# Scores of the first attention as three products of high and low parts

### What does this kernel compute?

```python
q = (latent @ wq.T).reshape(B, S_q, H, D)        # B=2, S_q=64, H=16, D=64, latent = layernorm(x)
k = (inputs @ wk.T).reshape(B, S_kv, HK, D)      # S_kv=1024, HK=4 key heads, 4 query heads share one
v = (inputs @ wv.T).reshape(B, S_kv, HK, D)
q = rmsnorm(q, q_norm_w); k = rmsnorm(k, k_norm_w)
scores = jnp.einsum('bkgqd,bksd->bkgqs', q, k)
attn = jax.nn.softmax(scores.astype(jnp.float32), axis=-1)
out = jnp.einsum('bkgqs,bksd->bkgqd', attn, v)   # then @ wo.T, added to x
```

### Which lines change?

`qT0` and `kT0` are each held as a high part of type float32r, written by ScalarE as before, and a low part (the PSUM value less the high part), written by VectorE in `q_lo` and `k_lo`. Each score half becomes three accumulating float32r products (high by high, low by high, high by low), issued so that the two row halves still alternate. TensorE's waits on `kT0` and `qT0` become waits on `klo0` and `qlo0`. VectorE gets eight `k_lo` of 128 x 512 and four `q_lo` of 128 x 512; the first two row maxima stand between the last three `k_lo`. The function `low`, which was there before, is one `tensor_tensor` subtraction.

```diff
@@ -116,7 +116,8 @@
 
         wo0 = new("wo0", [P, 8, D])
         r_k = region(4 * 4 * B * S)
-        kT0 = place("kT0", [P, 2, B * S], F32, r_k)
+        kT0_hi, kT0_lo = (place(f"kT0_{x}", [P, 2, B * S], F32R, r_k + n * 8 * B * S)
+                          for n, x in enumerate(("hi", "lo")))
         wdn = place("wdn", [P, E1 + 1, D], F32, r_k)
 
         kT1 = place("kT1", [P, KT, B * S], F32, r_k)
@@ -136,7 +137,7 @@
         r_p = region(4 * 3 * S)
         prob = place("prob", [P, 3, S], F32, r_p)
         wq0 = place("wq0", [P, KT, H0 * D0], F32, r_p)
-        qT0 = new("qT0", [P, B, H0, T])
+        qT0_hi, qT0_lo = (new(f"qT0_{x}", [P, B, H0, T], F32R) for x in ("hi", "lo"))
         rw0 = new("rw0", [P, KT, E0])
         b2 = new("b2", [P, D])
         wq1 = new("wq1", [P, KT, 2 * D])
@@ -428,7 +429,7 @@
                 if p >= NCTX // 2 - 2:
                     pe.wait_ge(sem("kn0"), NCTX - 2)
                 elif p >= 2:
-                    pe.wait_ge(sem("kT0"), p - 1)
+                    pe.wait_ge(sem("klo0"), p - 1)
                 elif p == 0:
                     pe.wait_ge(sem("kept"), nth(KEPT, "lnA"))
                 for ft in range(2):
@@ -450,7 +451,7 @@
 
                 pe.wait_ge(sem("q_ready"), 2 if n == 0 else 4)
                 if n >= 2:
-                    pe.wait_ge(sem("qT0"), n - 1)
+                    pe.wait_ge(sem("qlo0"), n - 1)
                 dst = (bank_c, bank_d)[n % 2].rearrange("p (b h t) -> p b h t", b=B, h=4)
                 for j in range(4):
                     mm = pe.transpose(dst[:, :, j, :],
@@ -461,21 +462,22 @@
 
                 b, r = divmod(i, TILES // B)
                 if i == 0:
-                    pe.wait_ge(sem("qT0"), 4)
-                    pe.wait_ge(sem("kT0"), NKEY // 2)
+                    pe.wait_ge(sem("qlo0"), 4)
+                    pe.wait_ge(sem("klo0"), NKEY // 2)
                 if i == 1:
-                    pe.wait_ge(sem("kT0"), NCTX // 2 - 2)
+                    pe.wait_ge(sem("klo0"), NCTX // 2 - 2)
                 if i == 8:
-                    pe.wait_ge(sem("kT0"), NCTX // 2)
+                    pe.wait_ge(sem("klo0"), NCTX // 2)
                 if i >= 2:
                     pe.wait_ge(sem("exp0"), i - 1)
                 pair, odd = divmod(r // 2, 2)
-                for c in range(S // 512):
-                    at = 64 * ((odd + c) % 2)
-                    mm = pe.matmul(scores(0, i)[:, c * 512:(c + 1) * 512],
-                                   qT0[at:at + 64, b, 2 * r:2 * r + 2, :],
-                                   kT0[at:at + 64, pair, b * S + c * 512:b * S + (c + 1) * 512],
-                                   start=True, stop=True)
+                for n, (q, k) in enumerate(((qT0_hi, kT0_hi), (qT0_lo, kT0_hi), (qT0_hi, kT0_lo))):
+                    for c in range(S // 512):
+                        at = 64 * ((odd + c) % 2)
+                        mm = pe.matmul(scores(0, i)[:, c * 512:(c + 1) * 512],
+                                       q[at:at + 64, b, 2 * r:2 * r + 2, :],
+                                       k[at:at + 64, pair, b * S + c * 512:b * S + (c + 1) * 512],
+                                       start=(n == 0), stop=(n == 2))
                 mm.then_inc(sem("score0"), 1)
 
             def score1(i):
@@ -786,7 +788,7 @@
             def k_keep(p):
 
                 act.wait_ge(sem("k_turn0"), p + 1)
-                act.activation(kT0[:, :, 2 * p * P:(2 * p + 2) * P],
+                act.activation(kT0_hi[:, :, 2 * p * P:(2 * p + 2) * P],
                                turn_bank(p)[:, :].rearrange("p (f k) -> p f k", f=2),
                                ACT.Copy).then_inc(sem("kT0"), 1)
 
@@ -810,7 +812,7 @@
                 act.wait_ge(sem("q_turn0"), n + 1)
                 if n == 0:
                     act.wait_ge(sem("qk_w"), 1)
-                act.activation(qT0[:, :, 4 * n:4 * n + 4, :],
+                act.activation(qT0_hi[:, :, 4 * n:4 * n + 4, :],
                                (bank_c, bank_d)[n % 2].rearrange("p (b h t) -> p b h t", b=B, h=4),
                                ACT.Copy, scale=s_("qk_w")).then_inc(sem("qT0"), 1)
 
@@ -1023,6 +1025,21 @@
                                       [P, 2, 2, D0]),
                                   ALU.mult).then_inc(sem("kn0"), 1)
 
+            def k_lo(p):
+
+                dve.wait_ge(sem("kT0"), p + 1)
+                keys = slice(2 * p * P, (2 * p + 2) * P)
+                low(kT0_lo[:, :, keys], turn_bank(p)[:, :].rearrange("p (f k) -> p f k", f=2),
+                    kT0_hi[:, :, keys], "klo0")
+
+            def q_lo(n):
+
+                dve.wait_ge(sem("qT0"), n + 1)
+                hs = slice(4 * n, 4 * n + 4)
+                dve.scalar_tensor_tensor(qT0_lo[:, :, hs], (bank_c, bank_d)[n % 2].rearrange(
+                    "p (b h t) -> p b h t", b=B, h=4), s_("qk_w"), qT0_hi[:, :, hs].bitcast(F32),
+                    ALU.mult, ALU.subtract).then_inc(sem("qlo0"), 1)
+
             def row_max(l, i):
                 dve.wait_ge(sem(f"score{l}"), i + 1)
                 dve.tensor_reduce(nmx[:, l, i:i + 1], scores(l, i)[:], AX.X, ALU.max,
@@ -1118,8 +1135,8 @@
             ctx_lo_chunk(0)
             keep_turned("lnA", bank_a)
             ctx_lo_chunk(1)
-            for i in range(NCTX + 6):
-                if 2 <= i < NCTX + 2:
+            for i in range(NCTX + 2):
+                if i >= 2:
                     key_scale(i - 2)
                 if i < NCTX:
                     key_squares(i)
@@ -1140,8 +1157,16 @@
                                           "p (h d) -> p h d", h=4).unsqueeze(2).to_broadcast([P, 4, 2, D0]),
                                       s_("q0_rs", 16)[:, hs].unsqueeze(2).unsqueeze(3).to_broadcast(
                                           [P, 4, 2, D0]), ALU.mult).then_inc(sem("q_ready"), 1)
-                if i in (NCTX + 2, NCTX + 4):
-                    row_max(0, (i - NCTX - 2) // 2)
+                if 7 <= i < NCTX and i % 2 == 1:
+                    k_lo((i - 7) // 2)
+                if 13 <= i < 17:
+                    q_lo(i - 13)
+                if i == NCTX + 1:
+                    k_lo(5)
+                    row_max(0, 0)
+                    k_lo(6)
+                    row_max(0, 1)
+                    k_lo(7)
 
             attention(0)
```

### Where does the old version spend its time?

The page is one execution under the profiler, slowest core; times in us unless marked ns, Lnnn a source line. Parts: engine busy times, 40 slices in busy tenths (PEclk is TensorE's granted clock), DMA queues, the critical chain, the costliest instruction groups (busy, mean ns, idle before and its releaser), DMA issues.

```text
span 212.3 us, 4444 instructions
## 1 busy us (share of the span) xinstructions
PE 193.8 (91%) x1750; PEld 142.3 (67%) x1750; DVE 132.8 (63%) x291; ACT 110.9 (52%) x227; POOL 31.5 (15%) x39
## 2 busy tenths in 40 slices
PE   7699999889999999999999998999997875889993
PEld 6467878445565656889897984465665753679991
DVE  2466574589676763265355637988996354577774
ACT  2674757788676762044263476988786122022220
POOL 1239996700000000021000100000000010100000
PEclk9999999999999999999999999999999999999999
DMA  6999000000000000590000002992006400000000
GB/s 181 374 417 352 1 5 2 0 0 3 3 0 0 3 0 3 211 377 8 0 0 5 2 0 49 445 428 121 3 3 223 200 0 0 3 2 0 0 3 25
DMA packets 4035, 18.32 MB, mean 86 GB/s; under 512 B 808, under 2 KB 1712, under 8 KB 2992
## 3 DMA queue, kind: packets, MB, share of 16 engines
q1 hardware_dynamic: 4016, 18.05, 22.2%
HBM read 17.91 MB, written 0.13 MB: 85 GB/s over the span
## 4 chain that ended last, share of the span: by engine, by line
PE 74%; DVE 10%; issue 7%; ACT 5%; DMA 2%; POOLq 0%; POOL 0%; SPq 0%; DVEq 0%
PE bank L385 10%; PE bank L515 7%; PE wide L475 7%; PE bank L590 7%; PE bank L550 6%; PE wide L494 6%; PE bank L403 5%; PE bank L420 5%; PE wide L590 4%; DVE nmx L1028 3%; PE bank L769 3%; PE bank L557 3%; ACT prob L826 2%; DMA wkv_raw<-in_wkv 2%; DVE pt L1055 2%
## 5 line engine op out<-in xcount | busy, mean ns | idle before, releaser
L1028 DVE TENSOR_REDUCE nmx<-wide 128x1 f32<-128x1024 f32 x32 | 39.1, 1224 | 13.5 <-PE wide L475 7.9
L826 ACT ACTIVATE prob<-wide,nmx 128x1024 f32<-128x1024 f32 x32 | 35.6, 1114 | 5.4 <-DVE nmx L1028 4.8
L515 PEld LDWEIGHTS bank<-consts,prob 64*128 64x128 f32 x512 | 20.4, 138 | 22.4 <-issue 20.7
L836 ACT ACTIVATE pt<-bank 128x512 f32<-128x512 f32 x32 | 19.1, 597 | 13.2 <-PE bank L515 13.0
L515 PE MATMUL bank<-consts,prob 64*128 64x64 f32 x512 | 22.0, 225 | 3.5 <-DVE pt L1055 2.6
L319 POOL TENSOR_TENSOR sm<-sm,half 128x1 f32<-128x1 f32 x8 | 4.4, 552 | 138.9 <-DVE sm L975 133.4
L1055 DVE COPY pt<-bank 128x512 f32<-128x512 f32 x32 | 21.8, 683 | 3.8 <-PE bank L515 3.7
L475 PE MATMUL wide<-kT,qT 64*128 64x512 f32 x64 | 18.1, 641 | 1.4 <-ACT prob L826 0.8
L590 PEld LDWEIGHTS bank<-zT,wgu 128*128 128x128 f32 x136 | 17.5, 191 | 2.0 <-issue 1.4
L590 PE MATMUL bank<-zT,wgu 128*128 128x128 f32 x136 | 18.0, 276 | 0.8 <-DVE hid L1278 0.7
L494 PE MATMUL wide<-kT,qT 64*128 64x512 f32 x64 | 17.8, 636 | 0.3 <-ACT prob L826 0.2
(11 more groups left out here) (195 smaller groups left out, 334.8 us busy)
## 6 DMA issues: line engine op xcount, KB each, us to landing
wgu<-in_wgu SPq DMA_DIRECT2D x1, 2304.0 KB, 15.8
wdn<-in_wdn SPq DMA_DIRECT2D x1, 2176.0 KB, 8.6
w<-in_w SPq DMA_DIRECT2D x2, 1024.0 KB, 8.1
wgu<-in_wgu SPq DMA_DIRECT2D x1, 2048.0 KB, 10.8
ctx_raw<-in_ctxT SPq DMA_DIRECT2D x3, 512.0 KB, 8.4
wq<-in_wq SPq DMA_DIRECT2D x1, 1024.0 KB, 7.6
wo<-in_wo SPq DMA_DIRECT2D x1, 1024.0 KB, 12.5
watt<-in_watt SPq DMA_DIRECT2D x1, 1024.0 KB, 4.7
```

Of the source, the lines that this page charges most:

```text
L515: mm = pe.transpose(tr_ps[x][:, kt * T:(kt + 1) * T], prob[at, i % 3, kt * P:(kt + 1) * P], ident[at, at])
L826: act.activation(prob[:, i % 3], scores(l, i)[:], ACT.Exp, bias=nmx[:, l, i:i + 1], accum_out=sums[:, l, i:i + 1]).then_inc(sem(f"exp{l}"), 1)
L836: act.activation(pt_half(i, 0), tr_ps[0][:].rearrange("p (k q) -> p k q", k=NKEY), ACT.Copy).then_inc(sem(f"pt_even{l}"), 1)
L1028: dve.tensor_reduce(nmx[:, l, i:i + 1], scores(l, i)[:], AX.X, ALU.max, negate=True).then_inc(sem(f"nmx{l}"), 1)
```

### How long did it take before?

| what | value |
|---|---|
| median of 3 runs (lowest to highest) | 214.85 us (214.1 to 217.44) |
| the profiled execution: its time / its span | 214.25 us / 212.3 us |
| busy: TensorE matmul / VectorE / ScalarE / GpSimd | 193.8 / 132.8 / 110.9 / 31.5 us |
| row maximum, L1028, 32 of them | 1224 ns each |
| exponential, L826, 32 of them | 1114 ns each |
| copy of transposed probabilities, VectorE L1055 / ScalarE L836 | 683 / 597 ns each |
| chain that ended last: TensorE / VectorE / ScalarE | 74% / 10% / 5% of the span |
| first attention's scores, L475, share of that chain | 7% |
| granted TensorE clock | full in all 40 slices |

### What was expected?

The prediction took TensorE to bound most of the first attention, with VectorE pacing the earlier scores. It added 2.9 us at the start and took off 2.1 us in nine rounds: 214.85 + 0.8, about 215.7 us, range 212.7 to 219.2.

### Did it help?

The changed kernel took 218.94 us (median of 4 runs, 217.57 to 219.18), the kernel before 214.77 us (median of 4 runs) on the same chip. The profiled execution took 218.84 us, with a span of 216.9 us.

What follows compares the result with a forecast made beforehand.

Steps and rivals of the forecast that it cites:

- TensorE bounds the steady rounds, and stays the bound: First attention, scores 7 to 15: TensorE's round takes 2.56 us, against VectorE's 1.9 us and about as much on ScalarE.
- Row halves run side by side, so three steps take about 0.83 us and save 2.1 us in nine rounds: First attention's scores: three float32r steps, 0.69 us plus start, replace 1.06 us, saving 0.23 us a round.
- The rival that float32r halves would run one after the other: Scores: six products take 1.38 us, 0.32 more a round, total 220.6 us; slower by over 2% was given 0.12.
- The low keys up to tile 12 go into idle time: Key stage: VectorE's added operations up to tile 12, 0.68 us each, fit its idle time and add nothing.
- The first score comes 2.5 us later: Start of attention: the first score waits for the fourth low query behind three queued VectorE operations, costing 2.5 us.
- The last two low keys between row maxima add 0.4 us: Early scores, where VectorE sets the pace: two low key operations between row maxima add some 0.4 us.

### Why the kernel got slower, and where the prediction held

The main cause: VectorE's writing of the low parts holds TensorE up ahead of the attention, and costs more than the shorter scores give. With the three float32r products alone and no low parts, the kernel takes 0.987 of the time before, with both 1.016: the low parts cost 2.9%, 6.2 us, and the scores give 2.8. With the low parts cut to 8 elements and every wait left in its place it takes 0.9935, so 2.25% of the time, 4.8 us, hangs on the length of the twelve operations, the fall of the clock included.

The prediction was 215.7 us, with a range of 212.7 to 219.2; measured were 218.94. It had the direction, and the range by 0.3 us, and missed the size: it forecast 0.8 us and 3.4 were lost. The step that failed is the one that put the low keys up to tile 12 at nothing; a second loss, the clock, was in no step.

- "TensorE bounds the steady rounds, and stays the bound": held. The round went from 2.56 us to 2.39, and the chain through it is TensorE's.
- "Row halves run side by side, so three steps take about 0.83 us and save 2.1 us in nine rounds": held in kind. Six products take 0.89 us and not 0.83, so the rounds with values gave back 1.5 us and not 2.1, here as with the scores alone. The rival that float32r halves would run one after the other (1.38 us) did not come true.
- "The low keys up to tile 12 go into idle time", and so cost nothing: this failed. From 32 to 38 us VectorE was busy for only 2.48 of 6 us in the kernel before, but an idle engine is not one that is early. The key transposes waited three times, 2.1 us in sum, for low keys that stood behind other work in VectorE's queue, 1.8 to 3.4 us after their high keys had been written; and those transposes stand ahead of the next tile's products on TensorE. Up to the key transposes behind the products of tile 12 the stage took 2.2 us more than before. With the keys' low parts alone it took 1.6 us more, and with both kinds in a profile whose key stage began as late as that one's 1.6 us too; with the queries' alone it took no more.
- "The first score comes 2.5 us later", behind the low parts from tile 12 on: right for the part that it counted. From the key transposes behind the products of tile 12 to the first score it took 9.9 us against 7.4. But the first score came 4.8 us later in all, measured from the first key transposes, since the 2.2 us above come on top. In that second half the keys' low parts alone cost nothing and the queries' alone 1.3 us, both 2.5: with both, the last low query stands behind a low key that the first score does not need.
- "The last two low keys between row maxima add 0.4 us": not shown as a loss. With TensorE kept busy the stretch from first score to first values was 12.6 us, as with no low parts at all; with the keys' alone it was 13.2, which no run explains.
- Not in the forecast: the clock. Behind the 2.3 us of idle time it fell to half for about 7 us and cost 1.4 us: with five small matmuls of zeros in that idle time it stayed full, the same stretch took 12.6 us instead of 14.0, and the ratio fell from 1.016 to 1.0095. The changed kernel's one execution whose mean clock leaves no room for this fall took 217.57 us, the other three 218.84 to 219.18. The Trainium skill's "TensorE: Matmul & The Clock Gate", under "HAM oscillation — how this bites in real kernels", tells of this for waits on DMA of some 3 to 5 us: when the next burst of matmuls starts, the array is back at the slow rate. The trace agrees in kind, with 1.00 ahead of the wait and 0.50 behind it, but the wait was one of 2.3 us, for VectorE.

What stays open: the kernel with low parts of 8 elements took 0.65% more than the one with none, where the stretches of their traces differ by 0.3 us up to the first values; the intervals just touch, and what the rest is was not settled. The 6.2 us are the low parts' by the runs, but only some 6.0 (4.7 and 1.3 in the two stretches) are located in the trace. And no run moved the low keys in VectorE's order, ahead of the later tile's squares. So it is shown that shorter operations in the same order would have avoided most of the loss, and not whether a better order for the full ones would have.

### What carries over to other kernels?

An engine that is busy 40% of a stage may still have no room for more if it is a link in a per-tile loop. Put the added operation into the order of its queue, and ask when its input is ready, what it stands behind, who waits for it and for how long. Additions in one queue can cost more together than singly (here 2.5 us against 1.3 in the second half of the key stage). Before work on a bounding engine is made shorter at the price of preparation elsewhere, time it with the preparation left out; here that would have shown 2.8 us to win, against operations of 8.4 us in sum (eight of 0.68, four of 0.74) on the other engine. Where a wait of TensorE can't be taken away, small matmuls in it can still save the clock behind it.

### What did the runs show of the hardware?

- Two row halves of 64 partitions, float32r, 512 columns: six products in 0.89 us (three steps of about 0.23 us, and a start), against 0.23 us for one product over the full array. Plain float32, two products: 1.06 us.
- The clock fell behind a single idle time of 2.3 us (1.12 of 2 us busy, then 0.57 of 2), in the profile of the changed kernel and in that of the low parts with plain float32 scores. It did not behind one of 1.7 us (1.39, then 0.90 of 2 us busy) in the kernel without the keys' low parts.
- The length of a wait does not settle it alone. In the second block TensorE sits idle for 2.2 us in all eight profiles, with the same code around it. The clock fell soon behind it, near 185 us, in five of them and stayed full in three, and the fall cost 1.0 us (127.3 to 127.5 us from the output projection to the end, against 126.4).
- VectorE took 0.16 us for a subtraction from PSUM on 8 elements a partition, and 0.68 us on 512.
